# Graph stage written out without a loop, token numbers renewed on VectorE, first groups' loads and scales in another order, dummy matmuls at the head

### What does this kernel compute?

```python
def _L0_gnn_ref(x, adj, W_rel, b_rel, W_root, ln_gamma, ln_beta):
    h = layer_norm(x, ln_gamma, ln_beta)
    agg = jnp.einsum('bij,bjh->bih', adj, h)
    conv = (jnp.einsum('bkh,ho->bko', agg, W_rel) + b_rel
            + jnp.einsum('bkh,ho->bko', h, W_root))
    return x + jax.nn.relu(conv)

def _L0_ffn_ref(x, Wg, bg, W1, b1, W2, b2):
    gate_scores = jnp.einsum('bsd,ed->bse', x, Wg) + bg
    topk_scores, topk_idx = jax.lax.top_k(gate_scores, K)       # K = 2 of E = 8
    topk_probs = jax.nn.softmax(topk_scores, axis=-1)
    ...
    for e in range(E):
        h = jax.nn.relu(jnp.einsum('bsd,hd->bsh', x, W1[e]) + b1[e])
        y = jnp.einsum('bsh,dh->bsd', h, W2[e]) + b2[e]
        out = out + combine[..., e:e + 1] * y
    return out

x = x + _L0_gnn_ref(_layernorm(x, axis=-1), adj, ...)
x = x + _L0_ffn_ref(_layernorm(x, axis=-1), ...)
```

### What was edited?

The loop of the graph stage is written out (32 groups and the pipeline's lead and tail, one after the other, on every engine). The renewal of the token numbers moves from POOL to VectorE, to the step in which it writes a row's gate values, and VectorE's `x1` itself waits for the scatters from its ring buffer. The parameters get three semaphores, one for each time of need, group 1's loads come ahead of the bias and the gate's parameters, and the bias is split after group 0's scales and group 1's statistics; ScalarE computes the skip of group 0 after the first transposed group is out. TensorE runs 14 matmuls of ones, with no use for the result, before its first work.

```diff
-        A_FULL, A_LAG = 5, 4
+        A_LAG = 4
         def run_a(eng, step):
-            step(0, -1)
-            pipeline(eng, step, A_FULL, GROUPS - 3, 3 + A_LAG)
+            for i in range(-1, GROUPS + A_LAG):
+                step(0, i)
...
             load_x(0, 0)
-            for dst, src in ((gamma_s[:, :], gamma), (beta_s[:, :], beta), (w_rel_s[:, :], w_rel),
-                             (w_root_s[:, :], w_root), (w_gate_s[:, :], w_gate),
-                             (b_gate_s[:, :], b_gate.partition_broadcast(P))):
+            for dst, src in ((gamma_s[:, :], gamma), (beta_s[:, :], beta)):
+                sp.dma_start(dst, src).then_inc(norm_loaded, 16)
+            for dst, src in ((w_rel_s[:, :], w_rel), (w_root_s[:, :], w_root)):
                 sp.dma_start(dst, src).then_inc(params_loaded, 16)
+            load_x(0, 1)
             sp.dma_start(b_rel_s[:, :], b_rel.partition_broadcast(P)).then_inc(bias_loaded, 16)
             load_adj(0, 0)
-            load_x(0, 1)
+            for dst, src in ((w_gate_s[:, :], w_gate), (b_gate_s[:, :], b_gate.partition_broadcast(P))):
+                sp.dma_start(dst, src).then_inc(gate_loaded, 16)
...
-            def new_ids(t, c):
-                r = c % RING
-                pool.wait_ge(scattered[r], 16 * GB * (uses(t, c, RING) - 1))
-                apart(pool)
-                ids = rows_s[:, r, :, META_ID].bitcast(I32)
-                nc.gpsimd.tensor_scalar(ids, ids, RING * GB * P, None, ALU.add).then_inc(id_ready, 1)
-
             def scatter(t, c):
                 g, r = num(t, c), c % RING
                 pool.wait_ge(place_ready, g + 1)
-                pool.wait_ge(id_ready, g + 1)
...
             def step(t, c):
                 if runs(t, c, 4, GROUPS):
                     scatter(t, c - 4)
-                if runs(t, c, RING - 3, GROUPS - RING):
-                    new_ids(t, c + 3)
...
                 if runs(t, c, 0, GROUPS):
                     if isinstance(t, int) and c == 0:
-                        act.wait_ge(params_loaded, 16 * N_PARAMS)
+                        act.wait_ge(norm_loaded, 16 * 2)
                     hT_out(t, c)
+                if c == 0:
+                    skip_x(t, c)
                 if runs(t, c, -1, GROUPS):
                     norm_x(t, c + 1)
                 if runs(t, c, 2, GROUPS):
                     x1T_out(t, c - 2)
-                if runs(t, c, -1, GROUPS):
+                if c >= 0 and runs(t, c, -1, GROUPS):
                     skip_x(t, c + 1)
...
-                dve.wait_ge(id_ready, g + 1)
+                if not isinstance(g, int) or g >= RING:
+                    dve.wait_ge(scattered[r], 16 * GB * (uses(t, c, RING) - 1))
...
             def meta_gate(t, c):
-                r = c % RING
+                g, r = num(t, c), c % RING
+                if not isinstance(g, int) or g >= RING:
+                    ids = rows_s[:, r, :, META_ID].bitcast(I32)
+                    nc.vector.tensor_scalar(ids, ids, RING * GB * P, None, ALU.add)
...
             x_stats(0, 0)
             x_aggr(0, 0)
             vars_(0, -2, True, False)
-            dve.wait_ge(bias_loaded, 16)
-            link(nc.vector.tensor_copy(b_part[:, 0, :], b_rel_s[:, :]))
-            ...
+            def split_bias():
+                dve.wait_ge(bias_loaded, 16)
+                link(nc.vector.tensor_copy(b_part[:, 0, :], b_rel_s[:, :]))
+                ...
...
-                first = isinstance(t, int) and c < 0
+                first = c <= 1
                 if not first:
                     now(x_stats, -2)
...
                 if first:
                     now(x_stats, -2)
+                if c == -1:
+                    split_bias()
...
+            def warm(bank_, n):
+                for _ in range(n):
+                    nc.tensor.matmul(bank_[:, :].rearrange("p (b e) -> p b e", e=P), ones_bf[:, :],
+                                     ones_bf[:, :].unsqueeze(1).to_broadcast([P, GB, P]), start=True, stop=True)
+
+            pe.wait_ge(pool_step, 1)
+            warm(ps_spare, 14)
             pe.wait_ge(pool_step, N_CONST)
-            pe.wait_ge(params_loaded, 16 * N_PARAMS)
-            nc.tensor.matmul(ps_gate[:, 0:E], negmean[:, :], w_gate_s[:, :], start=True, stop=True).then_inc(gate_mean_done, 1)
```

More of the change, by code:

```diff
@@ L191, in build_gnn_moe @@
         y_s = sb("y_s", [P, 4, P])
+        norm_loaded = sem("norm_loaded")
         params_loaded = sem("params_loaded")
+        gate_loaded = sem("gate_loaded")
         bias_loaded = sem("bias_loaded")
@@ L235, in build_gnn_moe @@
         place_ready = sem("place_ready")
-        id_ready = sem("id_ready")
         scattered = [sem(f"scattered{i}") for i in range(RING)]
@@ L285, in build_gnn_moe @@
         stored = [sem(f"stored{i}") for i in range(RING)]
-        N_PARAMS = 6
         N_CONST = 12
@@ L486, in settle @@
                 pool.wait_ge(pool_step, made[0])
+            make(nc.gpsimd.memset(ones_bf[:, :], 1.0))
             make(nc.gpsimd.memset(ident[:, :], 0.0))
-            make(nc.gpsimd.memset(ones_bf[:, :], 1.0))
             make(nc.gpsimd.memset(negmean[:, :], -1.0 / P))
@@ L506, in _ @@
             settle()
-            pool.sem_inc(id_ready, RING)
             assert made[0] == N_CONST
@@ L900, in _ @@
             vars_(0, -2, True, False)
-            dve.wait_ge(bias_loaded, 16)
-            link(nc.vector.tensor_copy(b_part[:, 0, :], b_rel_s[:, :]))
[L903 to L906, removed]
+            def split_bias():
+                dve.wait_ge(bias_loaded, 16)
+                link(nc.vector.tensor_copy(b_part[:, 0, :], b_rel_s[:, :]))
+                link(nc.vector.tensor_tensor(b_rest[:, 0, :], b_rel_s[:, :], b_part[:, 0, :], ALU.subtract))
+                link(nc.vector.tensor_copy(b_part[:, 1, :], b_rest[:, 0, :]))
+                link(nc.vector.tensor_tensor(b_rest[:, 1, :], b_rest[:, 0, :], b_part[:, 1, :], ALU.subtract))
+                nc.vector.tensor_copy(b_part[:, 2, :], b_rest[:, 1, :]).then_inc(split_ready, 1)
             def step(t, c):
@@ L1234, in rel_root @@
                 at_least(pe, rel_ready, g)
+                if g == 0:
+                    pe.wait_ge(params_loaded, 16 * 2)
                 for b in range(GB):
@@ L1265, in step @@
                 now(rel_root, 0)
+                if c == 0:
+                    pe.wait_ge(gate_loaded, 16 * 2)
+                    nc.tensor.matmul(ps_gate[:, 0:E], negmean[:, :], w_gate_s[:, :], start=True, stop=True).then_inc(gate_mean_done, 1)
                 now(gate, 2)
+            def warm(bank_, n):
[4 more added lines that the diff above has]
+            warm(ps_spare, 14)
             pe.wait_ge(pool_step, N_CONST)
-            pe.wait_ge(params_loaded, 16 * N_PARAMS)
-            nc.tensor.matmul(ps_gate[:, 0:E], negmean[:, :], w_gate_s[:, :], start=True, stop=True).then_inc(gate_mean_done, 1)
             nc.tensor.matmul(ranks.rearrange("p (b e) -> p b e", e=PAIRS), ones_bf[:, :],
```

### What did one profiled run look like?

The page is one execution under the profiler, slowest core; times in us unless marked ns, Lnnn a source line. Parts: engine busy times, 40 slices in busy tenths (PEclk is TensorE's granted clock), DMA queues, the critical chain, the costliest instruction groups (busy, mean ns, idle before and its releaser), DMA issues.

```text
span 768.3 us, 25072 instructions
## 1 busy us (share of the span) xinstructions
PE 702.8 (91%) x6255; PEld 688.5 (90%) x6255; DVE 625.7 (81%) x3813; ACT 451.4 (59%) x1477; POOL 458.5 (60%) x580
## 2 busy tenths in 40 slices
PE   3999898999159999999999899999999899999994
PEld 3899898998159999999999899999999899999994
DVE  5799898999948888888888788888888788877664
ACT  4999797996125554555544455455455455455983
POOL 4077776777735555555555555555466676664776
PEclk9999999999569999999999999999999999999998
DMA  4355454541321421224144423334753315463663
GB/s 139 106 155 151 134 146 130 150 129 55 112 91 37 115 87 53 81 72 124 35 112 146 144 90 116 112 99 122 226 145 96 106 51 156 128 176 93 95 125 32
DMA packets 46350, 85.93 MB, mean 112 GB/s; under 512 B 11024, under 2 KB 14864, under 8 KB 46272
## 3 DMA queue, kind: packets, MB, share of 16 engines
q1 hardware_dynamic: 29232, 55.47, 25.8%
q0 software_dynamic: 17040, 29.60, 14.4%
HBM read 183.28 MB, written 18.94 MB: 263 GB/s over the span
## 4 chain that ended last, share of the span: by engine, by line
PE 57%; DVE 13%; issue 10%; DMA 9%; POOL 7%; ACT 2%; POOLq 0%; SPq 0%; DVEq 0%; ACTq 0%
PE bank L1322 14%; PE bank L1299 14%; PE bank L1331 13%; PE bank L1307 13%; POOL routed_rows L566 6%; DMA out_rows<-y_s,id_x 4%; DMA xin<-routed_rows,place_in 3%; PE bank L1285 2%; DVE ystat L784 2%; DVE xstat L769 2%; DVE which L863 1%; DVE rows_s L833 1%; ACT h_a L726 1%; DVE top L856 1%; DMA routed_rows<-rows_s,place_i 1%
## 5 line engine op out<-in xcount | busy, mean ns | idle before, releaser
L601 POOL DMA_INDIRECT out_rows<-y_s,xin x128 | 125.8, 983 | 169.8 <-DVE y_s L1138 141.0
L711 ACT ACTIVATE yn<-xin 128x128 f32<-128x128 f32 x128 | 63.2, 494 | 211.1 <-DMA xin<-routed_rows,place_in 211.1
L726 ACT ACTIVATE h_a<-bank,w1a 128x128 f32<-128x128 f32 x512 | 146.1, 367 | 48.2 <-PE bank L1299 47.3
L1146 DVE TENSOR_SCALAR h_b<-bank,w1b 128x128 f32<-128x128 f32 x512 | 144.1, 344 | 29.7 <-PE bank L1307 29.7
L566 POOL DMA_INDIRECT routed_rows<-rows_s,place_i x128 | 126.9, 991 | 63.7 <-issue 32.0
L584 POOL DMA_INDIRECT xin<-routed_rows,place_in x128 | 124.1, 970 | 41.1 <-issue 41.1
L1322 PE MATMUL bank<-w2a,h_a 128*128 128x128 f32 x1024 | 137.3, 277 | 5.9 <-ACT h_a L726 5.2
L1299 PE MATMUL bank<-xT,w1a 128*128 128x128 f32 x1024 | 136.3, 276 | 1.0 <-ACT xT L736 1.0
L1307 PE MATMUL bank<-xT,w1b 128*128 128x128 f32 x1024 | 136.1, 276 | 0.0
L1331 PE MATMUL bank<-w2b,h_b 128*128 128x128 f32 x1024 | 135.3, 275 | 0.7 <-DMA w2b<-in_w 0.7
L1322 PEld LDWEIGHTS bank<-w2a,h_a 128*128 128x128 f32 x1024 | 125.4, 193 | 8.0 <-ACT h_a L726 6.8
(11 more groups left out here) (159 smaller groups left out, 1271.8 us busy)
## 6 DMA issues: line engine op xcount, KB each, us to landing
w2a<-in_w SPq DMA_DIRECT2D x128, 320.0 KB
w2b<-in_w SPq DMA_DIRECT2D x128, 320.0 KB
w1a<-in_w SPq DMA_DIRECT2D x128, 258.0 KB
w1b<-in_w SPq DMA_DIRECT2D x128, 258.0 KB
x_in<-in_x SPq DMA_DIRECT2D x32, 256.0 KB, 2.7
adj_in<-in_adj SPq DMA_DIRECT2D x32, 256.0 KB, 3.1
w2x<-in_w SPq DMA_DIRECT2D x7, 320.0 KB, 3.2
routed_rows<-rows_s,place_i POOLq DMA_INDIRECT x128
```

Of the source, the lines that this page charges most:

```text
L601: pool.indirect_dma_start(out=out, out_offset=bass.IndirectOffsetOnAxis(ap=xin[:, r, META_ID:META_ID + 1].bitcast(I32), axis=0), in_=y_s[: ...
L711: nc.scalar.activation(yn[:, p, :], rows[:, 0:P], ACT.Identity, bias=rows[:, META_S:META_S + 1], scale=rows[:, META_R:META_R + 1]).then_in ...
L726: last = nc.scalar.activation(h_a[:, p, k * P:(k + 1) * P], ps_ha[p][:, k * P:(k + 1) * P], ACT.Relu, bias=b1[:, H + k:H + k + 1])
L1146: last = nc.vector.tensor_scalar(h_b[:, p, k * P:(k + 1) * P], ps_hb[p][:, k * P:(k + 1) * P], w1b_s[p][:, H + k:H + k + 1], 0.0, ALU.add, ...
```

### How fast was the old version?

| | before |
|---|---|
| median of three runs | 773.55 us (770.15 to 774.15) |
| the profiled execution's own time | 770.23 us |
| its span | 768.3 us |
| PE, DVE, ACT, POOL busy in the span | 91%, 81%, 59%, 60% |
| graph stage | 0 to about 215 us |
| expert stage | about 215 us to the end |

### What was expected?

POOL's scatters bound the graph stage, with VectorE next at 5.20 us a group; 3.4 + 6.0 + 4 gives 13.4 us, and the dummy matmuls may save one more. Predicted 759 us, range 752 to 766.

### Did it help?

Faster: a run takes 1.1% less time than it did.

The kernel after takes 765.0 us (median of four runs, 762.43 to 768.17) against 773.5 us; the ratio is 0.989 with a 95% interval of 0.984 to 0.993. It is 8.5 us faster, where 14.5 us were forecast.

What follows compares the result with a forecast made beforehand.

Steps and rivals of the forecast that it cites:

- POOL sets the end of the stage: Graph stage, first 215 us: POOL's scatters set the end, 5.42 us a group, without a pause to the last at 212.70 us.
- The renewal: Token numbers' renewal leaves POOL, 0.37 us a group; VectorE then limits the period to about 5.28 us, so 3.4 us gained.
- The loop's turns: Graph stage's loop: VectorE, and behind it POOL, stood still twice, 2.77 and 3.23 us; writing it out gains 6.0 us.
- The head: Start of the graph stage: VectorE waited 3.22 us for the bias; splitting it later starts everything some 4 us earlier.
- The dummy matmuls: TensorE at the head: they may save one more microsecond.
- The strongest counter-case: Straight code stalls VectorE some 3 us every second group: twelve stalls, 36 us, about 790 us; slower at all: chance 0.02.
- What was carried through: Expert stage behind the graph stage, over 540 us, stays as it is, so the gain arrives at the end.

### Why was the prediction right, and what was too large in it?

**The main cause.** The kernel is 8.5 us faster because the graph stage ends earlier: its last scatter is issued at 203.85 us in place of 212.70, and the expert stage starts 7.9 us earlier. Three parts share in it. With the loop written out and nothing else changed, POOL went from its first to its last scatter in 170.5 us in place of 174.7: 4.2 us, and the kernel took 0.992 of the time before (0.989 to 0.994). With the renewal of the token numbers on VectorE as well it was 166.9 us: 3.6 us more, at a ratio of 0.987 (0.981 to 0.993). The new head, alone, moved the first scatter to 37.01 us, from 38.0 to 39.9 us in four traces with the old head: 1.0 to 2.9 us, at a ratio of 0.997 (0.994 to 1.000). In the first pair of traces 4.2 + 3.6 + 1.0 gives 8.8 us, and 8.85 us were measured on the last scatter. The forecast had 6.0 for the loop, 3.4 for the renewal, 4 for the head and 1 for the dummy matmuls, 14.4 us in all; the measured 765.0 us lies in its range of 752 to 766 us, at the slow end, because the loop and the head brought less and the dummies nothing that can be seen.

**POOL sets the end of the stage: right.** With the loop written out alone POOL kept its 5.43 us a group, although VectorE had no stall left. Each of POOL's scatters takes 0.96 us of its own time and 0.30 us to the next. The Trainium skill, in "DMA: Bandwidth & Descriptors", section "Latency and other measured facts", gives about 1 us to the first byte of a DMA that GpSimd issues and puts it down to the work of GpSimd's cores; the 0.96 us for which POOL is busy with a scatter in the traces are close to that, while the time to the first byte was not measured here. No other instruction of POOL runs in this time.

**The renewal: right in its size.** The forecast was that POOL would be rid of 0.37 us a group and that VectorE, next in line, would stop the gain at a period of 5.28 us, worth 3.4 us. The period became 5.24 to 5.26 us in most groups and the part was worth 3.6 us. VectorE's operation costs what was estimated from the spacing of its small operations: its next one starts 0.07 us behind it (timeline of VectorE after), and VectorE's steps, mostly 5.16 to 5.21 us apart with the loop written out alone, are mostly 5.24 to 5.25 us apart with the renewal as well.

```profile
93.02 0.16 DVE L864 TENSOR_SCALAR rows_s<-rows_s 128x4 int32<-128x4 int32 x1
93.09 0.15 DVE L865 TENSOR_TENSOR rows_s<-top 128x4 f32<-128x4 f32 x1
```

**The loop's turns: the mechanism right, the term too large.** VectorE stood still 2.77 and 3.23 us at two turns, and the sum counted 6.0 us. But it had just argued that POOL is the slower one, and a slower engine is behind and has work queued: it misses only what its queue doesn't cover. Nor did POOL work without a pause up to its last scatter, as the forecast had it: at the two turns it waited 1.68 and 2.33 us for VectorE. POOL's periods there were 6.84 and 7.49 us, against 5.43 for other groups: 1.4 + 2.1 = 3.5 us. The first scatters of four groups, from the timeline of POOL in the kernel before:

```profile
81.24 1.05 POOL L566 DMA_INDIRECT routed_rows<-rows_s,place_i  x1 [0.27 <-issue]
...
88.08 1.04 POOL L566 DMA_INDIRECT routed_rows<-rows_s,place_i  x1 [1.68 <-DVE place_i L896]
...
126.14 1.04 POOL L566 DMA_INDIRECT routed_rows<-rows_s,place_i  x1 [0.27 <-issue]
...
133.63 1.04 POOL L566 DMA_INDIRECT routed_rows<-rows_s,place_i  x1 [2.33 <-DVE place_i L896]
```

These could have been read before the change. The remaining 0.7 us of the 4.2 lie outside these two periods, 0.5 us of it in the last two groups. The counterproof: in the kernel after, where VectorE is the slower one and POOL has no queue, one turn put back cost 3.3 us with a stall of 3.08 us. So the two parts of the change belong together: with the renewal moved and the loop kept, each turn should cost its full stall. That combination, with all its turns, was not tried. The Trainium skill, in "Runtime: NRT & Kernel Launch", section "Instruction fetch mechanics", says that a taken branch to code that isn't at hand stalls until it is fetched, and gives this as a reason to write loops out. The traces agree with both halves, 2.77 to 3.23 us a turn and no such stall of VectorE in the graph stage of any kernel with the loop written out; that the fetch is the cause of the 3 us was not measured by itself.

**The head: right at its start, too large at its end.** The forecast took the wait for the bias on VectorE (3.22 us, and the split) as the head's delay and let everything start 4 us earlier. The first part came true: the first normalized group starts at 5.99 us in place of 10.43, 4.4 us earlier. But the first scatter came only 1.0 us earlier. The first trace of before flatters the old head a little, since the bias landed early in it: against the three later traces of the old head the first scatter came 2.7 to 2.9 us earlier. Either way the term was too large, since the same chain met the bias again. These are lines of TensorE and then of VectorE and ScalarE in the kernel after, with ScalarE's first group in the kernel before (10.43) last:

```profile
7.69 0.66 PE L1228 MATMUL bank<-ident,n_s 128*128 128x128 f32 x4 [2.00 <-ACT n_s L647]
9.98 1.42 PE L1238 MATMUL bank<-w_rel_s,hT 128*128 128x128 f32 x8 [1.64 <-ACT hT L670]
13.95 0.61 PE L1243 MATMUL bank<-b_rel,ones_bf 128*128 128x512 bf16 x1 [2.55 <-DVE b_rel L932]
14.35 1.92 PE L1245 MATMUL bank<-w_root_s,hT 128*128 128x128 f32 x8
16.06 0.43 PE L1270 MATMUL bank<-w_gate_s,negmean 128*128 128x8 f32 x2
```

```profile
11.59 0.20 DVE L807 RECIPROCAL coef<-root 128x8 f32<-128x8 f32 x1 [2.58 <-ACT xl_s L655]
...
13.34 0.55 DVE L932 COPY b_rel<-b_sum 128x512 bf16<-128x512 bf16 x1
16.53 0.16 DVE L934 TENSOR_TENSOR w_gate_c<-w_gate_s,bank 128x8 f32<-128x8 f32 x1 [2.64 <-PE bank L1270]
```

```profile
5.99 1.64 ACT L647 ACTIVATE n_s<-x_in,coef 128x128 f32<-128x128 f32 x4 [0.61 <-DVE coef L816]
9.05 0.21 ACT L632 ACTIVATE root<-var 128x8 f32<-128x8 f32 x1 [1.42 <-DVE var L798]
...
17.36 0.21 ACT L632 ACTIVATE root<-var 128x8 f32<-128x8 f32 x1 [1.87 <-DVE var L798]
```

```profile
10.43 1.65 ACT L655 ACTIVATE n_s<-x_in,coef 128x128 f32<-128x128 f32 x4 [5.05 <-DVE coef L822]
```

VectorE joins the bias only behind a reciprocal that waits 2.58 us for ScalarE's skip, which the change had moved later; TensorE waits 2.55 us for the joined bias; VectorE then waits 2.64 us for the gate's mean, which the change had put behind that matmul, and ScalarE 1.87 us for VectorE. With the bias joined earlier in the kernel after, and nothing else changed, the first group's rows came 1.4 us earlier and the first scatter 0.73 us. So the second wait for the bias is shown as a part of the loss, and not as all of it. TensorE ran at half clock up to 19.7 us in that execution, 2.07 us for eight passes that take 1.16 in the kernel after, and another execution with the head of the kernel after and half clock up to 22 us had its first scatter 1.1 us later; how much the clock cost was not separated.

**The dummy matmuls: one microsecond was allowed for, none can be seen.** Without them the first scatter is at 36.90 us (with them 36.98), the last at 203.93 us (203.85), in one execution; three with dummies and the same head lay between 36.98 and 38.09. They do speed up what follows directly, 1.42 in place of 2.08 us, but TensorE then has little to do until the bias comes. The kernel after by stretches of 2 us (busy time of TensorE, its weight loads, VectorE, ScalarE and POOL with the number of instructions, then the granted clock, the DMA share and GB/s):

```profile
6.00:8.00 2.00, 0.31 (x3) 0.32 (x4) 1.76 (x8) 1.63 (x4) 0.00 (x0) 1.00 0.64 130
8.00:10.00 2.00, 0.36 (x5) 0.13 (x2) 0.95 (x8) 0.95 (x3) 1.55 (x28) 1.00 0.66 246
10.00:12.00 2.00, 1.40 (x8) 1.10 (x8) 0.37 (x4) 1.46 (x4) 2.00 (x34) 0.68 0.72 276
12.00:14.00 2.00, 0.05 (x1) 0.06 (x2) 1.82 (x9) 1.69 (x5) 1.94 (x44) 0.50 0.76 231
14.00:16.00 2.00, 2.00 (x9) 1.91 (x10) 0.00 (x0) 1.49 (x4) 0.43 (x4) 0.50 0.08 31
```

The granted clock falls to 0.50, which is 1.2 GHz, before the bias comes, after two stretches in which TensorE was busy for 0.31 and 0.36 us, with waits of 2.00 and 1.64 us; the matmuls behind the bias start at the lower clock. The Trainium skill, in "TensorE: Matmul & The Clock Gate", section "Loop structure matters more than you think", says that TensorE goes cold where a long wait stands before every matmul; the trace agrees in kind, with a fall to 0.50 after the waits named above.

**The strongest counter-case did not come.** It was that straight code would stall VectorE for some 3 us in every second group; in the graph stage of the kernels with the loop written out no wait of VectorE of this kind is longer than 0.2 us.

**What was carried through:** no run shows that the expert stage gave back some of the gain or added to it. In nine traces it took 547.6 to 554.9 us, and both ends of this range are the unchanged kernel. This spread of 7 us is as large as the effect; it is why the marks of the graph stage, repeatable to 0.2 us between first and last scatter, were used for the parts. What makes the expert stage differ stays open. The chip may have a share, since four traces from one chip lie at 549.1 to 553.0 us and three from another at 553.7 to 554.9; but the unchanged kernel's time alone ranged from 772.8 to 781.7 us over 13 executions on one chip.

### What carries over to other kernels?

Price a stall on the engine whose last instruction sets the end, not on the engine that shows it: if that engine lags and has a queue, it loses only what the queue doesn't cover, and it loses all of it once it has been made faster. When a wait is moved out of the first step of a chain, follow the moved work to the next place at which the chain needs it, and look at what was moved behind that place. Where a stage of interest is followed by one whose duration varies, compare marks inside the traces (first and last instruction of one kind) and use the total only as a check.

### What did the runs show of the hardware that was not expected?

A load of 64 KB that is spread to all partitions for the bias let VectorE go on at 8.35, 9.40, 9.65 and 9.74 us in four executions with the same order of loads; with group 1's rows issued ahead of it, VectorE was never seen to wait for it, although it was issued only 0.46 us earlier. At the head of the kernel after TensorE's clock fell from 2.4 to 1.2 GHz between 10 and 12 us with no wait of TensorE above 2.00 us since its dummy matmuls, and it rose again at about 17.6 us; in another execution with the same head it rose at about 22.0 us. Without the dummy matmuls the profile's column for the granted clock shows 1.00 through the whole head, though the first eight passes took 2.08 us there, as long as at 0.50: at the start of a trace the durations are the better guide.
